# Two decoder layers on eight cores: root's table, stack zeros, context products and filler matmuls

**Trace summary.** The page is one execution under the profiler, slowest core; times in us unless marked ns, Lnnn a source line. Parts: engine busy times, 40 slices in busy tenths (PEclk is TensorE's granted clock), DMA queues, the critical chain, the costliest instruction groups (busy, mean ns, idle before and its releaser), DMA issues.

```text
span 209.4 us, 3971 instructions; the slowest of 8 cores (208.2 to 209.4 us)
## 1 busy us (share of the span) xinstructions
PE 172.7 (82%) x1484; PEld 100.7 (48%) x1484; DVE 116.9 (56%) x320; ACT 132.5 (63%) x208; POOL 83.5 (40%) x202
## 2 busy tenths in 40 slices
PE   7998989879777999899299996995269999897864
PEld 2375566658366544343057563432035544332643
DVE  0457887763344997653241748551756987621142
ACT  7676687366465497676338397886637388583450
POOL 8038888259960352348504003839200323110000
PEclk9999999999999999999859999799959999999699
DMA  5911000039977000000000000029000000000000
GB/s 136 241 63 13 3 7 4 5 111 260 172 153 214 11 0 3 0 0 5 9 5 0 0 0 0 3 85 142 2 3 0 0 3 2 0 3 0 0 0 25
DMA packets 7298, 8.81 MB, mean 42 GB/s; under 512 B 3401, under 2 KB 5065, under 8 KB 7273
## 3 DMA queue, kind: packets, MB, share of 16 engines
q1 hardware_dynamic: 6137, 5.75, 11.8%
q0 software_dynamic: 992, 2.36, 5.5%
q10 hardware_dynamic: 144, 0.39, 0.7%
HBM read 7.48 MB, written 0.98 MB: 40 GB/s over the span
## 4 chain that ended last, share of the span: by engine, by line
PE 61%; DVE 23%; ACT 9%; issue 5%; DVEq 0%
PE ps L659 11%; DVE mx L1374 7%; PE ps L589 6%; PE ps L616 5%; PE ps L949 3%; ACT probs L1125 3%; PE ps L768 3%; PE ps L811 2%; PE ps L471 2%; PE ps L604 2%; PE ps L623 2%; PE ps L817 2%; PE ps L627 2%; PE ps L696 2%; PE ps L825 1%
## 5 line engine op out<-in xcount | busy, mean ns | idle before, releaser
L1125 ACT ACTIVATE probs<-ps 128x1024 f32<-128x1024 f32 (+1 forms) x48 | 45.7, 954 | 14.5 <-PE ps L637 8.4
L1374 DVE TENSOR_REDUCE mx<-ps 128x1 f32<-128x512 f32 x64 | 40.5, 684 | 10.6 <-PE ps L589 10.5
L589 PE MATMUL ps<-ks_c,qc 128*128 128x512 bf16 x64 | 22.3, 386 | 1.3 <-DVE mx L1374 0.7
L392 POOL CAST nat<-mx 128x4 bf16<-128x4 f32 x16 | 3.2, 201 | 48.5 <-DVE mx L1374 48.5
L659 PE MATMUL ps<-probs,v_c 128*32 128x256 f32 x256 | 19.6, 389 | 1.0 <-ACT probs L1125 0.5
L616 PE MATMUL ps<-qc,ks_c 128*128 128x256 bf16 x128 | 19.3, 273 | 0.0
L1390 DVE RECIPROCAL rden<-ps 128x8 f32<-128x8 f32 x20 | 4.1, 206 | 26.9 <-PE ps L768 26.8
L471 PE MATMUL ps<-mask_qk,identb 128*128 128x512 bf16 x58 | 15.7, 424 | 0.0
L616 PEld LDWEIGHTS ps<-qc,ks_c 128*128 128x128 bf16 x128 | 11.4, 98 | 4.6 <-issue 2.5
L1381 DVE TENSOR_REDUCE mx<-ps 128x2 f32<-128x512 f32 x16 | 11.0, 688 | 3.2 <-PE ps L606 2.5
L659 PE MATMUL ps<-probs,v_a 128*32 128x256 f32 (+1 forms) x192 | 11.2, 352 | 1.6 <-ACT probs L1125 1.5
(11 more groups left out here) (298 smaller groups left out, 396.5 us busy)
## 6 DMA issues: line engine op xcount, KB each, us to landing
chk<-ctx_all SPq DMA_DIRECT2D x1, 1344.0 KB, 16.8
ks_c<-parts_k_c POOLq DMA_DIRECT2D x8, 128.0 KB, 4.7
chk<-x_all SPq DMA_DIRECT2D x1, 1024.0 KB, 9.0
parts_k_c<-parts_ck POOLq DMA_DIRECT2D x2, 384.0 KB, 3.4
f2w<-w_f SPq DMA_DIRECT2D x1, 576.0 KB, 5.2
f1w<-w_f SPq DMA_DIRECT2D x1, 512.0 KB, 7.3
ks_c<-parts_k_c POOLq DMA_DIRECT2D x8, 64.0 KB, 6.6
wa<-w_a ACTq DMA_DIRECT2D x1, 384.0 KB, 5.6
```

The lines of the kernel that those rows point to most:

```text
L589: return nc.tensor.matmul(o, pair_of(h)[base:base + n, qt * P:(qt + 1) * P], k_stack[k][base:base + n, h * SC:(h + 1) * SC], start=True, s ...
L1125: nc.scalar.activation(o[:, :, 0:n], slot[:, :, 0:n], ACT.Exp, scale=SCALE, bias=eps_col[:, 2:3] if c.kind == "hyper" else 0.0).then_inc(A ...
L1374: return nc.vector.tensor_reduce(mx[:, f:f + 1], src, AX.X, ALU.max, negate=True)
```

**Starting point.**

| what | value |
|---|---|
| time, median of 3 runs (lowest to highest) | 211.46 us (211.3 to 211.54) |
| the profiled execution's own time | 211.26 us |
| span of that execution, slowest core (core 3) | 209.4 us |
| span of the other cores | 208.2 to 209.2 us |
| mean granted TensorE clock, core 3 / cores 0, 4, 7 | 0.950 / 0.967 |
| busy share of the span: PE, DVE, ACT, POOL | 82%, 56%, 63%, 40% |
| chain of waits by engine: PE, DVE, ACT, issue | 61%, 23%, 9%, 5% |

**Task.**

```python
# x: (8, 256, 128), ctx_768: (8, 512, 96); one batch to a core
x = x + L0_attn(layernorm(x))          # causal differential attention, 32 query heads, 8 key heads, width 8
x = x + L0_xattn(layernorm(x), ctx)    # 16 heads over 512 context positions, scores clipped at 10000
x = x + L0_ffn(layernorm(x))           # binarised weights, 128 -> 512 -> 128, gelu
x = x + L1_attn(layernorm(x))          # hyperbolic attention, 16 heads, log map and exp map around it
x = x + L1_xattn(layernorm(x), ctx)    # 16 heads over the context, then relu MLP 128 -> 256 -> 128
x = x + L1_ffn(layernorm(x))           # dequantised int weights, silu(gate) * up, 128 -> 384 -> 128
```

**Change tried.** ScalarE asks for the table of the square root before it writes zeros, and it writes 1536 of the 4096 columns; VectorE writes the other 2560. The product for the context keys moves behind the first two transposes of a0, that for the context values behind the first six stack batches. The mask casts and the lambda sums of VectorE move behind or into the a0 split. The small load of the bias columns moves ahead of the context loads. The counts of filler matmuls change (25 to 16 at the start, 8 to 20 ahead of the norm of c1, 15 to 12 ahead of that of a1), and new ones of 2 to 4 stand behind the transposes of every norm and in the tails of c0, a1 and c1.

```diff
--- before.py
+++ after.py
@@ -54,11 +54,14 @@
 SAFE_SQUARES = (0.9 * CLAMP / SCALE) ** 2
 
 
-WARM = dict(a0=25, a1=18, c1=6)
+WARM = dict(a0=16, a1=18, c1=6)
 STACK_BANK = (1, 2, 3, 0)
 GRAMS = (0, 21, 4)
-NORM_WARM = dict(f1=5, a1=15, c1=8, f2=6)
+NORM_WARM = dict(f1=5, a1=12, c1=20, f2=6)
+TURN_WARM = dict(c0=2, f1=2, a1=4, c1=2, f2=2)
+TAIL_WARM = dict(c0=0, a1=2, c1=2)
 PIECE = 256
+ZEROS = 2560
 
 
 BATCHES = ([("k", 0, 0), ("k", 0, 1)] + [("q", u, i) for u in (0, 1) for i in range(4)]
@@ -488,6 +491,11 @@
                 for j in range(TILES):
                     last = nc.tensor.transpose(bank(7)[:, j * P:(j + 1) * P], x[:, j, :], ident)
                 last.then_inc(N["tp"], 1)
+                if k == "a0" and r == 0:
+                    pe.wait_ge(ld["second"], 16 * 3)
+                    project_ctx_keys(0, 4)
+                if r == 0:
+                    keep_warm(1, TURN_WARM.get(k, 0))
                 pe.wait_ge(N["xT"], n + 1)
 
             def project_a0(r=0):
@@ -667,10 +675,12 @@
                 if k == "a0":
                     for b in range(c.early):
                         batch_pe(b, r)
+                    if r == 0:
+                        project_ctx_values(0, 5)
                     pe.wait_ge(A["order"], 3 * (r + 1))
                     pe.wait_ge(A["order_late"], 17 * r + 3)
                     pe.wait_ge(ini["keys"], 1)
-                    pe.wait_ge(ini["zeros"], 1)
+                    pe.wait_ge(ini["zeros"], 2)
                     pe.wait_ge(ini["masks"], 2)
                     pe.wait_ge(split_ck["h"], 1)
                 elif k != "a1":
@@ -758,6 +768,8 @@
                         if kts[-1] == c.key_tiles - 1:
                             last.then_inc(A["av"], 1)
                     else:
+                        if i == c.groups - 1 and k != "a0":
+                            keep_warm(1, 2)
                         pe.wait_ge(A["av_ev"], g0 + i + 1)
                         if max_turned:
                             pe.wait_ge(A["m_ev"], max_turned)
@@ -775,10 +787,13 @@
                 n = base + r
                 if k == "a0" and r == 0:
                     alphas_pe(0, c.fills)
+                keep_warm(1, TAIL_WARM.get(k, 0))
                 pe.wait_ge(A["o_add"] if k == "a0" else A["o_nrm"], counts(k, r + 1)[2])
                 for j in range(TILES):
                     last = nc.tensor.transpose(bank(0)[:, j * P:(j + 1) * P], o_all[:, j, :], ident)
                 last.then_inc(T["o_tp"], 1)
+                if k != "a0":
+                    keep_warm(2, 2)
                 if k == "c1":
                     return
                 if k == "a0" and r == 0:
@@ -816,6 +831,8 @@
                 for ht in range(tiles):
                     nc.tensor.matmul(bank(ht)[:, 0:S], w1[:, ht * P:(ht + 1) * P], src, start=True, stop=True)\
                         .then_inc(ffn["up"], 1)
+                if k == "c1":
+                    keep_warm(3, 2)
                 mlp_out_pe(k, tiles, w2)
 
             def swiglu_pe():
@@ -947,12 +964,9 @@
             pe.wait_ge(ini["eps"], 4)
             for _ in range(WARM["a0"]):
                 nc.tensor.matmul(bank(0), ones_b[:, 0:P], ones_b, start=True, stop=True)
-            pe.wait_ge(ld["second"], 16 * 2)
-            project_ctx_keys(0, 4)
             pe.wait_ge(ld["a0"], 16)
             norm_pe("a0")
             project_a0()
-            project_ctx_values(0, 5)
             pe.wait_ge(ini["identb"], 1)
             attention_pe("a0")
             tail_pe("a0")
@@ -1204,11 +1218,11 @@
 
             act.dma_start(wa0[:, :], in_a0).then_inc(ld["a0"], 16)
             act.wait_ge(ini["eps"], 3)
-            x = qs[64:P, :].bitcast(F32)
+            nc.scalar.activation(eps_col[:, 3:4], eps_col[:, 0:1], ACT.Sqrt)
+            x = qs[64:P, :].bitcast(F32)[:, ZEROS:]
             nc.scalar.activation(x, eps_col[64:P, 0:1].broadcast_to([64, x.shape[1]]), ACT.Copy, scale=0.0).then_inc(ini["zeros"], 1)
             norm_act("a0")
             xT_act("a0")
-            act.wait_ge(ld["const"], 16 * 3)
             ctx_keys_act(0, "c0")
             split_a0_act()
             ctx_values_act(0)
@@ -1315,12 +1329,19 @@
                 dve.wait_ge(att["a0"]["tp"], len(BATCHES) * r + b + 1)
                 nc.vector.tensor_copy(*batch_move(b)).then_inc(att["a0"]["order"], 1)
 
+            def masks_dve():
+                dve.wait_ge(ld["const"], 16 * 2)
+                nc.vector.tensor_copy(mask_kq[:, :], consts[:, 0:P]).then_inc(ini["masks"], 1)
+                nc.vector.tensor_copy(mask_qk[:, :, :], consts[:, P:2 * P].unsqueeze(1).broadcast_to([P, 4, P])).then_inc(ini["masks"], 1)
+
             def split_a0_dve(r=0):
                 for j in range(TILES if r else 1):
                     rest_a0(j, r)
                     for what in "kq":
                         middle_a0(j, r, what)
                         low_a0(j, r, what)
+                if r == 0:
+                    masks_dve()
                 for b in BY_DVE:
                     batch_dve(b, r)
 
@@ -1635,13 +1656,11 @@
             for i, value in enumerate((LN_EPS, 1.0 + EPS, L1_SHIFT)):
                 nc.vector.memset(eps_col[:, i:i + 1], value).then_inc(ini["eps"], 1)
             nc.vector.memset(hid[:, 0, :], ONES_BF16).then_inc(ini["eps"], 1)
+            nc.vector.memset(qs[64:P, :].bitcast(F32)[:, 0:ZEROS], 0.0).then_inc(ini["zeros"], 1)
             dve.wait_ge(ld["x"], 16)
             norm_dve("a0")
-            dve.wait_ge(ld["const"], 16 * 3)
-            nc.vector.tensor_copy(mask_kq[:, :], consts[:, 0:P]).then_inc(ini["masks"], 1)
-            nc.vector.tensor_copy(mask_qk[:, :, :], consts[:, P:2 * P].unsqueeze(1).broadcast_to([P, 4, P])).then_inc(ini["masks"], 1)
+            split_a0_dve()
             lambda_sums()
-            split_a0_dve()
             nc.vector.memset(m_last[:, :].bitcast(F32), 0.0).then_inc(ini["pick"], 1)
             dve.wait_ge(ini["pick"], 1)
 
@@ -1903,9 +1922,9 @@
                 sp.dma_start(ctxT[:, :], ctx_all[0]).then_inc(gen["ctx"], 16)
 
             sp.dma_start(x_res[:, :, :], x_all[0].rearrange("(p j) d -> p j d", j=TILES)).then_inc(ld["x"], 16)
-            for dst, src in ((ctxT[:, :], ctx_all[0]), (w_ctx[:, :], in_ctx)):
+            for dst, src in ((cols[:, :], in_cols), (ctxT[:, :], ctx_all[0]), (w_ctx[:, :], in_ctx)):
                 sp.dma_start(dst, src).then_inc(ld["second"], 16)
-            for dst, src in ((cols[:, :], in_cols), (consts[:, :], in_const),
+            for dst, src in ((consts[:, :], in_const),
                              (lam_in[:, :, :].rearrange("p a n -> p (a n)"), in_lam)):
                 sp.dma_start(dst, src).then_inc(ld["const"], 16)
             for dst, src in ((rows[:, :, :].rearrange("p a d -> p (a d)"), in_rows), (w_c0[:, :], in_c0), (f1w[:, :], in_f1)):
```

**Predicted.** It took the kernel as bound by small hand-overs between TensorE, ScalarE and VectorE, and by TensorE's clock where waits let it fall; -0.2 + 0.3 - 0.2 - 0.6 + 0.1 = -0.6 us gave 210.9 us, between 209.8 and 212.0.

**After the run.** Run time went down by 1.5%.

The changed kernel takes 208.35 us (208.22 to 208.69) against 211.50 us for the kernel before, run beside it, a ratio of 0.9853 with a 95% interval of 0.9835 to 0.987: 3.1 us faster.

The account below looks back on a forecast made before the run.

Parts of the forecast that it names:

- The opening: Start of the kernel up to the first projection: transposes 0.7 to 1.2 us earlier, but only 0.2 us gained.
- The tail of the first cross attention: Behind the flag wait of c0: two fillers at clock 0.50 cost about 0.85 us against a 0.47 us wait, 0.3 us lost.
- The tail of the last cross attention: Tail of c1, clock averaging 0.66: with fillers the clock holds more often than not, 0.6 us gained.
- Ahead of the last cross attention: Before c1: twelve more fillers shorten the idle stretch ending at clock 0.50; transposes and projection gain about 0.2 us.
- Elsewhere: In the remaining places the fillers just fit their waits, 0.1 us lost.

**Why the prediction was wrong.**

It forecast 210.9 us, between 209.8 and 212.0; the kernel takes 208.35 us, 3.1 us faster than before. The direction was right, and so was the claim that the clock in the tail of the last cross attention is where the fillers pay. Three terms of its sum failed, and a fourth gave nothing on the slowest core.

**The main cause: two gains of like size, the opening and the clock.** With the opening changed alone and every filler between the blocks as before, the kernel took 209.85 us, 0.9922 of the kernel before (0.9896 to 0.9949), which is about 1.65 us where the forecast had 0.2. The remaining 1.4 to 1.5 us come from the fillers between the blocks, which change how long TensorE runs at half clock. On the slowest core the traces split the 3.08 us up to the last norm into 1.19 in the opening, 0.45 between the norms of the first cross attention and of the second self attention, 0.14 behind that, and 1.30 from the norm of the last cross attention to the last norm.

**The opening, forecast at 0.2 us.** This is the step that failed most. The prediction knew that the transposes would come 0.7 to 1.2 us earlier, and then took the gain away again: it counted the context product as one more piece in a row between the transposes and the projection, and two fillers behind it that the code does not have at this norm. In the trace the transposes and ScalarE's copy of them no longer stand behind the product: on the slowest core they are done at 7.74 us, while TensorE still waits for the context weights until 7.94, and on five others the copy runs beside the product. The projection starts 0.96 us behind the start of the product, against 1.83 us with the old order put back alone, which moved the projection from a median of 8.90 us to 9.67 and gave a kernel at 0.9926 of the one before.

The second half of the miss is that one core was read for eight. On the slowest core, the one of the profile before, the 25 opening fillers ended at 8.2 us and the context weights seemed to set the start. On the other seven cores nothing waited for the weights: the fillers themselves lasted longer, to about 9.6 us on the worst, and held TensorE past the moment when its inputs were there (the normed tokens at 8.5 us). The same 25 matmuls took 6.96 us on one core and 8.52 us on another. With 25 instead of 16 put back alone, the transposes started at a median of 8.63 us instead of 7.25 and the kernel stood at 0.9918 of the one before.

The early table is needed as well: with ScalarE's zeros and the late load put back alone, the normed tokens were ready at 8.5 us on every core and the kernel stood at 0.9931. "ScalarE: Activation LUTs" of the Trainium skill, section "What ACT_TABLE_LOAD costs", gives about 1283 ns for the load whatever the set; the trace agrees, with 1.28 us. The section adds a drain of about 1380 ns to each switch; here the square root started 0.02 us behind the load, with no such gap. Each of the three undone alone moves the projection from a median of 8.90 us to 9.67 to 9.76 us, about 0.8 us, while all undone gives 10.50 us. They gate the same start, so their losses do not add up: any two without the third keep about half of the 1.6 us. What each gives alone was not tried.

**The tail of the first cross attention, forecast as 0.3 us lost.** The sign was wrong: 0.45 us were gained on the slowest core and 0.8 us on the median. The prediction priced the two fillers behind the flag at half clock, since the clock was at 0.50 when TensorE came back there. In the changed kernel the clock of the slowest core was still full at that moment, as on five others. There each filler cost 0.21 us, the pair fitted its wait, and the transposes and the pair together took 0.91 us up to the next product, against 1.17 before the change. On the two cores where the clock had already fallen the price has the forecast sign but is smaller: 1.33 us, some 0.16 more than without the pair. And the clock then stood at half speed for 3.4 us on seven of eight cores, where before the change it stood so for 6.8 on seven. Over all kernels here the short stretch is found on 47 of 64 cores with the fillers of this tail and of the norm behind it, and on 6 of 24 without them. With these alone taken out, five cores were back at 6.8 us, the stage took 54.23 us against 53.78 and the kernel 209.17 us, 0.9894 of the one before. So about 0.45 of the 0.8 us hang on them; the rest came with the changed opening alone (54.24 us). Which of the pairs shortens the stretch was not tried apart, and that the clock is still full at the return is partly luck: it was so on 36 of the 64 cores with them and on 8 of the 24 without. The mistake is to change the fillers and keep the clock of the old trace.

**The tail of the last cross attention, forecast as 0.6 us gained.** The mechanism was right and the size too small: 1.30 us on the slowest core. The prediction had itself found 0.7 us in one group of matmuls and "about as much again" around them, and then counted 0.6 of this 1.4 for doubt. The split was not as it said. The first group of the MLP shrank from 1.71 to 1.13 us, but the next group starts only 0.11 us earlier behind it; the second group, 2.42 us at half clock and 1.23 us at full clock, gave 1.19. The start of the first group behind the norm did not move (41.7 us in both). Without any filler in this tail the clock fell again on three of eight cores, the stage took 45.9 to 46.2 us there against 45.0 on the others, and the kernel took 210.25 us, 0.9938 of the one before. One pair between the last transposes and the MLP was enough to hold the clock on all 16 cores of two kernels, and six fillers without that pair on all eight of another. A kernel is as slow as its slowest core, so a fall on two cores of eight counts in full. "TensorE: Matmul & The Clock Gate" of the Trainium skill, section "What's actually happening", says that half speed is the default and activity releases it; the traces agree so far as the tail goes, where the clock falls on some cores if the short waits are left empty and on none if they are filled.

**Ahead of the last cross attention, forecast as 0.2 us gained.** The twelve added fillers did halve the stretch at half clock, from 6.8 to 3.4 us on all eight cores. On the slowest core this gave nothing: from the norm to the first matmul of the MLP it is 41.7 us before and after. The six cores whose clock had not fallen in the tail took 45.15 to 45.37 us for the stage before the change and 44.95 to 45.06 after it, about the 0.2 us forecast. With 8 fillers there instead of 20, and none behind the transposes, the median stage stayed at 44.95 us, but two of eight cores took 45.3 and 45.7 us. So the gain is real on some cores and nothing on the median of that kernel.

**Elsewhere, forecast as 0.1 us lost.** The remaining pairs cost nothing that the traces show: from the norm of the second self attention to that of the last cross attention the median is 37.12 us against 37.16, and from the last norm to the end 10.08 us in both.

What stays open: whether the falls of 3.4 us in the second self attention, seen on one to five cores of every kernel here, can be avoided, and why undoing any one of the three parts of the opening cost the whole kernel 1.4 to 1.7 us by the ratios, when it moved the first norm behind it by 0.8 to 0.9 us and the median core's span by about 1.0. The kernel's time is that of its slowest core, and on that core more of the time at half clock, or a later start than the median, came on top; whether the shift causes this is not shown. The earlier place of the small load of the bias columns was not tried alone, so its part in when the tokens and weights land is unknown.

**What to carry to other kernels.**

Read the stage boundaries on all cores before pricing a start: a filler run that ends just in time on one core may hold another back by more than a microsecond, and the kernel's time is that of the worst core. When several things end at nearly the same moment, look for what is left if all of them move: here any one of three left as it was cost half of the gain at this start. Price fillers by the clock that they themselves leave behind, and where the clock falls on some cores only, fill the short waits ahead of the fall: a single pair was enough here.

**What the runs showed of the hardware that was not expected.**

- The same 25 filler matmuls from the same start took 6.96 us on one core and 8.52 us on another of one execution. On the first the weight loads of the fillers came 0.43 us apart up to 4.2 us and then about 0.21, on the second up to 7.2 us; the granted clock in the records reads 1.00 over this whole stretch on both, so it does not show this start.
- In the tail of the last cross attention the clock fell with no wait of TensorE over 0.56 us in the three microseconds ahead of the fall: three waits of about 0.51, 0.56 and 0.47 us, the same on all ten cores where it fell. It fell on 10 of 24 cores without fillers there and on none of 64 with any of them.
- VectorE wrote 2560 columns of zeros on 64 partitions in 2.19 us, 0.86 ns a column by the record, which starts 0.59 us behind the write before it with nothing that the trace shows in between; that write, 256 columns, took 0.27 us or 1.05 ns a column. ScalarE wrote 1536 columns in 1.48 us and 4096 in 3.61, so by estimate 0.83 ns for each further column.
